# The sine product and the squares of queries and keys, cut at the PSUM bank

### What does this kernel compute?

```python
def rotary_xpos(q, k):
    ...
    q = q * cos * scale + rotate_half(q) * sin * scale
    k = k * cos / scale + rotate_half(k) * sin / scale
    return (q, k)

def _layer(x, wqkv, qs, ksc, wo, lg, lb, w1, b1, w2, b2):
    h = shift_token(x)
    qkv = h @ wqkv
    q, k, v = jnp.split(qkv, 3, axis=-1)
    ...
    q = l2norm(q) * qs
    k = l2norm(k) * ksc
    q, k = rotary_xpos(q, k)
    o = local_attention(q, k, v)
    x = x + o @ wo
    ...
```

### Which lines change?

The sine product becomes two instructions, one for the queries and one for the keys, so one for each PSUM bank, and each raises rot_ready; a tile now raises it twice, and all who wait for it count twice as far. The squares become two instructions in the same way, the first waiting for the first half of the sine product and the second for the second; only the second raises sq_ready. The cosine product stays one instruction.

```diff
 def rotate_add(n, par):
-    wait(pool, s["rot_ready"], N + 1)
+    wait(pool, s["rot_ready"], 2 * N + 2)
...
 def project_qk(n, par):
-    wait(pe, s["rot_ready"], N)
+    wait(pe, s["rot_ready"], 2 * N)
...
 def squares(n, par):
     N = base + n
-    wait(act, s["rot_ready"], N + 1)
-    wait(act, s["ss_ready"], N)
-    act.activation(sq[:, :], p_qk[:, :], ACT.Square).then_inc(s["sq_ready"], 1)
+    for i in range(2):
+        wait(act, s["rot_ready"], 2 * N + i + 1)
+        wait(act, s["ss_ready"], N)
+        ins = act.activation(sq[:, i * INNER:(i + 1) * INNER], p_qk[:, i * INNER:(i + 1) * INNER], ACT.Square)
+    ins.then_inc(s["sq_ready"], 1)
...
 def rotate(n, par):
     x = p_qk[:, :].rearrange("p (i h e) -> p i h e", i=2, e=DH)
-    for table, o in ((cos_t, rot1), (sin_t, rot2)):
-        tab = table[:, (n // B) * 2 * DH:(n // B + 1) * 2 * DH].rearrange("p (i e) -> p i e", i=2)
-        ins = dve.tensor_tensor(o[:, :].rearrange("p (i h e) -> p i h e", i=2, e=DH), x,
-                                tab.unsqueeze(2).to_broadcast([P, 2, AH, DH]), ALU.mult)
-    ins.then_inc(s["rot_ready"], 1)
+    def table_of(table):
+        return table[:, (n // B) * 2 * DH:(n // B + 1) * 2 * DH].rearrange("p (i e) -> p i e", i=2)
+
+    dve.tensor_tensor(rot1[:, :].rearrange("p (i h e) -> p i h e", i=2, e=DH), x,
+                      table_of(cos_t).unsqueeze(2).to_broadcast([P, 2, AH, DH]), ALU.mult)
+    for i in range(2):
+        o = rot2[:, i * INNER:(i + 1) * INNER].rearrange("p (h e) -> p h e", e=DH)
+        dve.tensor_tensor(o, x[:, i], table_of(sin_t)[:, i].unsqueeze(1).to_broadcast([P, AH, DH]), ALU.mult
+                          ).then_inc(s["rot_ready"], 1)
```

More of the change, by code:

```diff
@@ L632, in _ @@
                 if l + 1 < DEPTH:
-                    pool.wait_ge(s["rot_ready"], base + NT)
+                    pool.wait_ge(s["rot_ready"], 2 * (base + NT))
                     pool.wait_ge(s["vup_ready"], base + NT)
@@ L1118, in drain @@
                         pe.wait_ge(d["d_ffn"], 16 * 7)
-                    pe.wait_ge(s["rot_ready"], base + NT)
+                    pe.wait_ge(s["rot_ready"], 2 * (base + NT))
                     pe.wait_ge(s["sq_ready"], base + NT)
```

### What did one profiled run look like?

One profiled execution on the slowest core, in us unless ns is written; L12 is line 12 of the kernel. 1 busy time (PEld: TensorE's weight loads), 2 busy tenths in 40 slices (PEclk: granted clock), 3 DMA queues, 4 the chain that ended last, 5 costly groups with the idle time before them and its releaser, 6 DMA issues. The chain is left out here.

```text
span 413.3 us, 13811 instructions
## 1 busy us (share of the span) xinstructions
PE 392.4 (95%) x5363; PEld 263.6 (64%) x5363; DVE 332.0 (80%) x717; ACT 305.1 (74%) x658; POOL 289.0 (70%) x284
## 2 busy tenths in 40 slices
PE   5999999989999999999999998999999999999994
PEld 2566765657667676666765565676666767665563
DVE  4778878999889998999654568898998999863676
ACT  3888879677888888888754257788888888875324
POOL 2598898998888888787716256768787787761425
PEclk9999999999999999999999999999999999999998
DMA  7850000000000000000000000000000000000002
GB/s 194 298 130 4 3 3 3 2 2 3 14 8 16 10 9 11 13 9 8 9 13 9 0 2 3 8 9 12 12 7 10 14 9 10 12 5 16 16 28 65
DMA packets 21057, 10.42 MB, mean 25 GB/s; under 512 B 13252, under 2 KB 20224, under 8 KB 20992
## 3 DMA queue, kind: packets, MB, share of 16 engines
q1 hardware_dynamic: 20384, 9.32, 8.3%
q10 hardware_dynamic: 608, 0.21, 0.2%
HBM read 6.38 MB, written 1.05 MB: 18 GB/s over the span
## 5 line engine op out<-in xcount | busy, mean ns | idle before, releaser
L478 POOL TENSOR_TENSOR qr<-rot 128x1024 f32<-128x1024 f32 x32 | 75.8, 2370 | 29.2 <-POOL v_mix L510 15.0
L681 PE MATMUL psum<-wqkv_sb,h_t 128*128 128x512 f32 x192 | 93.4, 597 | 0.0
L487 POOL TENSOR_TENSOR qr<-qr,inv 128x1024 f32<-128x1024 f32 x32 | 60.9, 1902 | 22.0 <-ACT inv L1480 21.9
L2139 DVE TENSOR_REDUCE ss<-sq 128x16 f32<-128x1024 f32 x32 | 38.9, 1216 | 13.4 <-ACT sq L1469 13.4
L681 PEld LDWEIGHTS psum<-v_mix,probs_t 128*64 128x64 f32 x512 | 32.2, 137 | 22.7 <-ACT probs_t L1512 22.2
L2159 DVE TENSOR_REDUCE neg_max<-psum 128x4 f32<-128x512 f32 x64 | 40.9, 680 | 4.8 <-PE psum L681 4.5
L681 PE MATMUL psum<-z_t,w_sb 128*128 128x512 f32 (+1 forms) x96 | 44.7, 595 | 0.0
L1496 ACT ACTIVATE probs<-probs 128x512 f32<-128x512 f32 x62 | 38.0, 630 | 7.8 <-DVE probs L2166 5.3
L2131 DVE TENSOR_TENSOR rot<-psum,cos_t 128x1024 f32<-128x1024 f32 x32 | 39.1, 1223 | 5.5 <-PE psum L681 3.7
L681 PEld LDWEIGHTS psum<-wqkv_sb,h_t 128*128 128x128 f32 x192 | 31.6, 191 | 17.4 <-issue 16.2
L1440 ACT ACTIVATE gelu<-psum,columns 128x512 f32<-128x512 f32 (+1 forms) x24 | 16.4, 685 | 34.2 <-PE psum L681 34.2
(11 more groups left out here) (157 smaller groups left out, 903.4 us busy)
## 6 DMA issues: line engine op xcount, KB each, us to landing
wqkv_sb<-in_L_ffn_wqkv SPq DMA_DIRECT2D x1, 1536.0 KB, 9.7
hcat<-middle SPq DMA_DIRECT2D x32, 32.0 KB
hcat<-middle SPq DMA_DIRECT2D x32, 31.8 KB
out_x<-pong SPq DMA_DIRECT2D x7, 128.0 KB, 1.8
x_in<-in_L_attn_x SPq DMA_DIRECT2D x2, 384.0 KB, 4.3
w_sb<-in_L_ffn_w SPq DMA_DIRECT2D x1, 682.0 KB
cos_base<-rotary_cos SPq DMA_DIRECT2D x1, 512.0 KB, 5.0
sin_base<-rotary_sin SPq DMA_DIRECT2D x1, 512.0 KB, 6.1
```

The costliest lines, as they stand in the source:

```text
L478: pool.tensor_tensor(o, a, b[:, :, ::-1, :], ALU.add).then_inc(s["add_ready"], 1)
L487: pool.tensor_tensor(a, a, inv[:, :].unsqueeze(2).to_broadcast([P, 2 * AH, DH]), ALU.mult).then_inc(s["qr_ready"], 1)
L681: return pe.matmul(o, w, m, start=start, stop=stop, skip_group_check=skip)
L2139: dve.tensor_reduce(ss[:, 0:4 * AH:2], sq[:, :].rearrange("p (h e) -> p h e", e=DH), AX.X, ALU.add).then_inc(s["ss_ready"], 1)
```

### How long did it take before?

| What | Value |
|---|---|
| Time, median of 3 runs | 414.78 us (414.76 to 414.96) |
| Profiled execution: its own time, its span | 415.12 us, 413.3 us |
| Busy in the span: TensorE, VectorE, ScalarE, GpSimd | 392.4, 332.0, 305.1, 289.0 us |
| Granted TensorE clock, mean | 0.997 |
| Cosine product, sine product, 1024 columns, mean of one | 1223 ns, 1213 ns |
| Squares, 1024 columns, 32 of them, median of one | 1032 ns |
| Copy of the values, 512 columns, one of them | 0.61 us |
| Idle of ScalarE just before the squares, waiting for the products | 6.1 us, 4 times |
| Idle of VectorE just before the sum of squares, waiting for the squares | 13.4 us, 25 times |

### Did it help?

Change in run time: +0.4%.

The change makes the kernel slower by 0.4%: 416.47 us (median of 6 runs, 416.21 to 416.62) against 414.83 us for the kernel before in the same comparison; the ratio is 1.004, with a 95% interval of 1.0029 to 1.005. The profiled execution has a span of 414.8 us where before it had 413.3.

What follows compares the result with a forecast made beforehand. The prediction held that the end of ScalarE's squares lies on the loop of the 8.06 us attention step. An added 2.75 us over 25 steps, less 0.5 us credited, gave 417.0 us, range 415.3 to 418.6.

Steps and rivals of the forecast that it cites:

- the larger term: ScalarE's second start for the squares in the attention steps: 0.11 us more per step, 2.75 us over 25 steps.
- The early start can't be used in a steady step: In steady attention steps ScalarE's copy of the transposed probabilities drains just as squares start, 0.90 us after it; no gain.
- The added start of ScalarE: Squares as two 512-column activations in attention steps: 1.14 us against 1.03 whole, 0.11 us more per step, 2.75 us in all.
- The second half of the sine is ready in time: VectorE's sine product in two ends about 0.05 us later, still in time for the second half of the squares.
- The starts of the layers: Four squares that wait for the sine, 6.1 us in all, each could end 0.37 us sooner; 0.5 us of 1.5 credited.

### Why was the prediction right, and where it was off?

- **The outcome.** Slower was forecast, at 417.0 us, and 416.47 was measured. The main cause is that the two halves of the squares take 1.09 us on ScalarE where one instruction took 1.03, on a loop without slack: VectorE stands idle 0.49 us ahead of the sum of squares, until the squares end, and GpSimd 0.71 us ahead of its scaling, until the inverse norms come that follow from that sum. So every steady step of the attention, from one scaling on GpSimd to the next, grew from 8.06 to 8.13 us. With the squares alone cut in two, and the sine product left whole, the kernel took 416.41 us against 414.9 before; with the squares in four, the step was 8.26 us and the time 419.85. The measured 1.64 us are less than the 2.25 forecast because the larger term was too large, and they came as near as they did partly by luck: a pause of VectorE that was not foreseen (below) cost 0.31 us of them in the profiled execution.

- **The early start can't be used in a steady step.** This held. In a steady step ScalarE is still copying the transposed probabilities when the first half of the sine is done, and the squares start 0.90 us after that copy starts, before the change and after it.

- **The added start of ScalarE.** The mechanism was right and the size was not. The prediction put 0.11 us a step on it, from two exponentials of 512 columns that took 1.14 us together; the squares' own pair takes 1.09, so the price is 0.06 us. An exponential of that pair took 0.62 us and the two overlapped by 0.10; a half of the squares takes 0.605 and the two overlap by 0.12. The exponentials are another function and read SBUF where the squares read PSUM; which of the two makes the difference no run shows. Over the steady steps the added start comes to 0.06 x 25 = 1.5 us instead of 2.75. The Trainium skill, in "ScalarE: Activation LUTs", section "What ACT_TABLE_LOAD costs", gives an activation with immediate scale and bias 186 ns and 0.833 ns per column, with an overlap of about 93 ns between neighbours. By that page an added start is estimated at 186 - 93 = 93 ns; the trace agrees on one instruction (613 ns by the page, 605 ns measured for 512 columns) but not on the overlap: two of 605 ns in 1.09 us overlap by 0.12 us. The measurement decides, and the start is cheaper here than that estimate.

- **The second half of the sine is ready in time.** This held for the change as it was made: with the sine product in four instructions and the squares in two, the kernel took 416.33 us, no more than with the sine in two, though the sine took 1.41 us in place of 1.28. But the prediction gave the sine's length no weight in the kernel before, and there it had some. With the sine alone cut in two and the squares left whole, the squares started 0.95 us after the start of the copy in place of 0.90, every steady step grew by 0.05 us, and the kernel took 416.85 us. Before the change, the sine and the copy released the squares within some 0.04 us of each other. A delay of either side costs, and the two are not added up: they run side by side, and the squares go by the later.

- **The starts of the layers.** The prediction credited 0.5 us for the four tiles whose squares do wait for the sine, three among the first five tiles of the first layer and one at the start of the second. There, ScalarE's wait shrank from 6.1 to 4.1 us, and the scaling of the tiles behind came 0.13 us sooner in the first layer and 0.19 us sooner in the second, 0.32 us in all. So the credit was right in kind and 0.18 us too large.

- **What was not foreseen.** VectorE paused once, before one normalisation of an output tile in the first layer, and put the rest of the run 0.31 us back. In the one trace of each, the kernels with 32 more VectorE instructions showed the pause, before the same instruction (the change, and the sine alone in two); that with 96 more did not, nor did those with none added. Its cause is open. The parts of the measured trace, with eleven growing steps in the first layer and thirteen in the second, come to -0.13 + 11 x 0.06 + 0.31 - 0.19 + 13 x 0.06 = 1.43 us; the last scaling came 1.44 us later than before, and the two spans differ by 1.5.

### What carries over to other kernels?

Cutting an instruction so that its reader may start early pays only where the reader was waiting: look at what its engine does just before, and here ScalarE went from one copy straight into the squares. Each cut is another start, and on a loop without slack it is paid in every step, so its price must be measured on the same operation and source. Where two releases fall within a few hundredths of a microsecond of each other, the one that the trace doesn't name can bind as soon as it is touched.

### What did the runs show of the hardware?

A 1024-column activation out of PSUM took 1.03 us whole, 1.09 us in two and 1.22 us in four instructions; neighbours overlapped by 0.12 us, so an added start cost 0.06 us although a 512-column instruction by itself took 0.605 us. VectorE's product of 1024 columns out of PSUM took 1.21 us whole, 1.28 in two and 1.41 in four, about the same price per start. Also not expected was VectorE's single pause of 0.24 us with nothing to wait for, which was there in both traces with 32 added VectorE instructions and not in the one with 96; its cause is open.
